# Dense products as pairs of 64-row tiles, in halves around the transposed scores

### What does this kernel compute?

```python
B, T, C, H = 8, 512, 256, 16            # D = 16 per head, HIDDEN = 768
def layernorm(x): return (x - mean(x)) / sqrt(var(x) + 1e-5)

def reference(x, qkv_w, qkv_b, proj_w, proj_b, w_gate, w_up, w_down):
    xn = layernorm(x)                                    # x: [8, 512, 256] f32
    q, k, v = split_heads(xn @ qkv_w + qkv_b)            # each [8, 16, 512, 16]
    attn = softmax(q @ k.T * 16 ** -0.5)                 # [8, 16, 512, 512]
    a = merge_heads(attn @ v) @ proj_w + proj_b
    wg, wu, wd = (w.astype(f32) / 127 for w in (w_gate, w_up, w_down))   # int32 in -127..127
    h = silu(xn @ wg.T) * (xn @ wu.T)                    # [8, 512, 768]
    return x + a + h @ wd.T
```

### Which lines change?

Every dense product of the rows after the first preparation is now made of matmuls on 64 rows. Two outputs are made side by side (up with gate of the same tile, q with k, or two halves of one chunk in two banks): in the first half of the work array rows 0 to 63 add their part to output 0 while rows 64 to 127 add theirs to output 1; in the second half the two are exchanged. The first half stands behind both score products at the end of a visit. The second stands in the next visit, behind the first transposed score product; for the long products (down, and q with k) it stands behind the score product that follows. TensorE waits for the last matmul of a first half before it begins the second. Banks are named in the table.

The draining also changes: ScalarE now takes up, xn, q, k and the transposed maxima out of PSUM whole, ScalarE and GpSimd split them from SBUF, and GpSimd multiplies gate by up. Loads and stores of `resid` are in two halves. The core of the diff:

```diff
 STEADY = [
-    (0, 0, "v", 0, 0),
-    (1, 0, "v", 1, 0), (1, 2, "up", 4, 0),
-    (2, 0, "gate", 5, 0), (2, 1, "max", 1, 0), (2, 2, "up", 5, 0),
-    (3, 0, "xn", 0, 1), (3, 2, "xn", 1, 1),
-    (4, 0, "proj", 0, -1), (4, 2, "proj", 1, -1),
-    (5, 0, "q", 0, 1),
-    (6, 0, "k", 0, 1), (6, 1, "max", 2, 0),
-    (7, 0, "q", 1, 1),
-    (8, 0, "k", 1, 1),
-    (9, 0, "down", 0, 0), (9, 2, "down", 1, 0),
-    (10, 1, "max", 3, 0), (10, 2, "down", 2, 0),
-    (11, 0, "gate", 0, 1), (11, 2, "down", 3, 0),
-    (12, 0, "up", 0, 1), (12, 2, "gate", 1, 1),
-    (13, 0, "up", 1, 1), (13, 2, "gate", 2, 1),
-    (14, 0, "up", 2, 1), (14, 1, "max", 0, 1), (14, 2, "gate", 3, 1),
-    (15, 0, "up", 3, 1), (15, 2, "gate", 4, 1),
+    (0, 0, "up", 4, 0, (2,)), (0, 0, "gate", 4, 0, (0,)),
+    (1, 0, "v", 1, 0, (1, 2)),
+    (2, 0, "up", 5, 0, (1,)), (2, 0, "gate", 5, 0, (0,)), (2, 1, "max", 1, 0, (2,)),
+    (3, 0, "xn", 0, 1, (1,)), (3, 0, "xn", 1, 1, (2,)),
+    (4, 0, "proj", 0, -1, (0, 1)),
+    (5, 0, "q", 0, 1, (1, 2)),
+    (6, 0, "k", 0, 1, (0, 1)), (6, 1, "max", 2, 0, (2,)),
+    (7, 0, "proj", 1, -1, (0, 1)),
+    (8, 0, "q", 1, 1, (2,)), (8, 0, "k", 1, 1, (0,)),
+    (9, 0, "down", 0, 0, (1, 2)),
+    (10, 0, "down", 1, 0, (0, 1)), (10, 1, "max", 3, 0, (2,)),
+    (11, 0, "up", 0, 1, (1,)), (11, 0, "gate", 0, 1, (0,)),
+    (12, 0, "up", 1, 1, (2,)), (12, 0, "gate", 1, 1, (1,)),
+    (13, 0, "up", 2, 1, (0,)), (13, 0, "gate", 2, 1, (2,)),
+    (14, 0, "up", 3, 1, (1,)), (14, 0, "gate", 3, 1, (0,)), (14, 1, "max", 0, 1, (2,)),
+    (15, 0, "v", 0, 1, (1, 2)),
 ]
-TAKEN_AT = {("v", 0): (0, 2)}
+TOGETHER = {("up", i): ("gate", i) for i in range(KH)} | {("q", 1): ("k", 1)}
...
-STATS_AT = ((4, 2), (5, 2), (6, 2), (7, 2))
-AVERAGE_AT = (9, 2)
+STATS_AT = ((5, 1), (6, 1), (7, 1), (10, 1))
+AVERAGE_AT = (10, 2)
+RESID_AT = ((8, 0), (9, 2))
 ROW1_STATS_AT = ((0, 0), (0, 1), (0, 2), (1, 0))
 ROW1_AVERAGE_AT = (1, 1)
-HIGH_DELAY = 2
+HIGH_DELAY = 5
 SLOTS = 3
-LEAVE, INVERT, DIVIDE, RETURN, HIGH, LOW = 2, 2, 2, 5, 6, 6
+LEAVE, INVERT, DIVIDE, RETURN, HIGH, LOW = 1, 2, 2, 4, 5, 5
...
         o_bank = ps("o_bank", [P, TOK])
-        dense = [ps(f"dense{i}", [P, TOK]) for i in range(DENSE_BANKS)]
+        dense = ps("dense", [P, CHUNK_BANKS, TOK])
...
-        def bank_of(row, chunk):
-            return dense[(count(Row(row.like, row.like), ALL, chunk) - 1) % DENSE_BANKS]
+        def bank_of(chunk):
+            banks = chunk[5]
+            if len(banks) == 1:
+                return dense[:, banks[0], :].rearrange("p (h n) -> p h n", h=2)
+            return dense[:, banks[0]:banks[1] + 1:banks[1] - banks[0], 0:TOK // 2]
...
+            def hidden_product(row, chunk):
+                m = chunk[3]
+                (up,) = [c for c in chunks_of(row.like) if c[2:4] == ("up", m)]
+                wait_freed(pool, row, up)
+                wait_freed(pool, row, chunk)
+                nc.gpsimd.tensor_tensor(gated[:, m % 2, :], gated[:, m % 2, :], hid[:, m % 2, :],
+                                        ALU.mult).then_inc(hid_product, 1)
             def hidden_low(row, chunk):
-                n = count(row, ("up",), chunk)
-                pool.wait_ge(dense_free, count(row, ALL, chunk))
-                pool.wait_ge(hid_high, n)
                 m = chunk[3]
-                nc.gpsimd.tensor_tensor(hid_t[1][:, m, :], hid[:, m % 2, :], hid_t[0][:, m, :].bitcast(F32),
+                pool.wait_ge(hid_high, number(row, "up", m))
+                nc.gpsimd.tensor_tensor(hid_t[1][:, m, :], gated[:, m % 2, :], hid_t[0][:, m, :].bitcast(F32),
                                         ALU.subtract).then_inc(hid_low, 1)
...
+            def split_into_low(chunk, n):
+                _, _, kind, i, _, _ = chunk
+                pool.wait_ge(split_high, n + 1)
+                if kind == "xn":
+                    high, low = xn_t[0][:, i, :], xn_t[1][:, i, :]
+                else:
+                    which = 0 if kind == "q" else 1
+                    high, low = (qk_parts[i][:, which, at, :] for at in (HIGH_AT[which], 1 - HIGH_AT[which]))
+                nc.gpsimd.tensor_tensor(low, whole[:, WHOLE_AT[kind, i], :], high.bitcast(F32),
+                                        ALU.subtract).then_inc(split_low, 1)
...
+                if kind in ("xn", "q", "k") and row.has(0):
+                    n = len(SPLITS) * row.at + SPLITS.index((kind, i))
+                    if len(SPLITS) * row.like + SPLITS.index((kind, i)) >= 2:
+                        act.wait_ge(split_low, n - 1)
+                    to = halves(whole[:, WHOLE_AT[kind, i], :])
+                    if kind == "xn":
+                        nc.scalar.activation(to, bank, ACT.Copy).then_inc(act_free, 1)
+                    else:
+                        which = 0 if kind == "q" else 1
+                        nc.scalar.activation(to, bank, ACT.Identity, bias=qk_bias[:, KC * which + i:KC * which + i + 1]
+                                             ).then_inc(act_free, 1)
...
+                elif kind == "up":
+                    if number(Row(row.like, row.like), kind, i) > 2:
+                        act.wait_ge(hid_product, number(row, kind, i) - 2)
+                    nc.scalar.activation(halves(hid[:, i % 2, :]), bank, ACT.Copy,
+                                         scale=0.5 * QUANT ** 3).then_inc(act_free, 1)
...
+            def split_into_high(row, chunk, n):
+                _, _, kind, i, _, _ = chunk
+                wait_freed(act, row, chunk)
+                if kind == "xn":
+                    high = xn_t[0][:, i, :]
+                else:
+                    which = 0 if kind == "q" else 1
+                    high = qk_parts[i][:, which, HIGH_AT[which], :]
+                    act.wait_ge(spread[i], 16 * SPREADS * (row.at + 1))
+                nc.scalar.activation(high, whole[:, WHOLE_AT[kind, i], :], ACT.Copy).then_inc(split_high, 1)
...
+            def half_product(spec, swap):
+                banks, stationary, moving, stages = spec
+                terms = [(ready if n == 0 else None, term) for ready, those in stages for n, term in enumerate(those)]
+                for n, (ready, (a, b, k)) in enumerate(terms):
+                    if ready is not None and swap == 0:
+                        pe.wait_ge(*ready)
+                    for r in range(2):
+                        h = (r + swap) % 2
+                        rows = slice(HALF * r, HALF * (r + 1))
+                        done = nc.tensor.matmul(banks[h], stationary(h, a, k)[rows], moving(h, b, k)[rows],
+                                                start=swap == 0 and n == 0, stop=swap == 1 and n == len(terms) - 1,
+                                                tile_position=(HALF * r, 0))
+                return done
...
+            def spec_of(row, chunk, exact):
+                _, _, kind, i, offset, _ = chunk
+                made = made_together(row, chunk)
+                if len(made) == 2:
+                    banks = [dense[:, c[5][0], :] for c in made]
+                else:
+                    banks = [dense[:, b, 0:TOK // 2] for b in chunk[5]]
+                if kind == "q" and i == 0:
+                    n = len(SPLITS) * row.at + SPLITS.index(("xn", 1)) + 1
+                    return (banks, lambda h, a, k: w_qkv[a][:, k, 0:P], lambda h, b, k: xn_t[b][:, k, tokens(h)],
+                            [((split_high, n), terms_of(((0, 0), (1, 0)), KC)),
+                             ((split_low, n), terms_of(((0, 1),), KC))])
+                if kind == "k":
+                    return (banks, lambda h, a, k: w_qkv[a][:, k, C + P * i:C + P * (i + 1)],
+                            lambda h, b, k: xn_t[b][:, k, tokens(h)], [(None, terms_of(SPLIT, KC))])
+                if kind == "q":
+                    return (banks, lambda h, a, k: w_qkv[a][:, k, C * h + P * i:C * h + P * (i + 1)],
+                            lambda h, b, k: xn_t[b][:, k, :], [(None, terms_of(SPLIT, KC))])
+                if kind == "v":
+                    return (banks, lambda h, a, k: xn_t[a][:, k, tile(2 * i + h)],
+                            lambda h, b, k: w_qkv[b][:, k, 2 * C:3 * C], [(None, terms_of(SPLIT, KC))])
+                if kind == "up":
+                    return (banks, lambda h, a, k: (w_u, w_g)[h][a][:, k, tile(i)], lambda h, b, k: xn_t[b][:, k, :],
+                            [(None, terms_of(STATIONARY_EXACT if exact else SPLIT, KC))])
+                if kind == "down":
+                    return (banks, lambda h, a, k: hid_t[a][:, k, tile(2 * i + h)], lambda h, b, k: w_d[b][:, k, :],
+                            [(None, terms_of(MOVING_EXACT if exact else SPLIT, KH))])
+                return (banks, lambda h, a, k: ot_parts[:, k, a, tile(2 * i + h)], lambda h, b, k: w_p[b][:, k, :],
+                        [(None, terms_of(SPLIT, KC))])
...
+            def begin_product(row, chunk, exact):
+                wait_banks(row, made_together(row, chunk))
```

(130 more changed lines are left out.)

379 lines of the change are left out of this document (204 added, 175 removed).

### Where does the old version spend its time?

How to read it: one execution, slowest core, us unless ns; L and a number is a source line. 1 busy time by engine, 2 the same in 40 slices (tenths; PEclk the granted TensorE clock), 3 DMA queues, 4 the chain that set the end, 5 groups by cost and what they waited for, 6 DMA issues and landing times.

```text
span 618.0 us, 10940 instructions
## 1 busy us (share of the span) xinstructions
PE 599.4 (97%) x3594; PEld 327.1 (53%) x3594; DVE 494.6 (80%) x652; ACT 372.3 (60%) x482; POOL 173.0 (28%) x181
## 2 busy tenths in 40 slices
PE   7888999999999999999999999999999999999896
PEld 6655445555555555555555455555555555554353
DVE  5898887788887887888877888878878788778752
ACT  3545765675566665766556655666657665566563
POOL 3215134220622224321342206222152212222210
PEclk9999999999999999999999999999999999999999
DMA  8680192114622176012822137221760118210201
GB/s 285 226 136 3 69 236 56 53 37 140 169 53 52 35 209 149 17 36 102 235 56 52 35 133 174 51 52 35 197 162 14 41 69 232 61 53 3 69 2 38
DMA packets 38364, 59.11 MB, mean 96 GB/s; under 512 B 6080, under 2 KB 21440, under 8 KB 38336
## 3 DMA queue, kind: packets, MB, share of 16 engines
q1 hardware_dynamic: 38336, 58.74, 35.1%
HBM read 37.23 MB, written 20.97 MB: 94 GB/s over the span
## 4 chain that ended last, share of the span: by engine, by line
PE 90%; DVE 5%; ACT 3%; issue 1%; DMA 0%; POOL 0%; DVEq 0%; ACTq 0%; POOLq 0%
PE dense L948 38%; PE o_bank L938 20%; PE st_bank L907 17%; PE s_bank L924 11%; DVE neg_max L705 2%; ACT probs L582 2%; PE dense L962 1%; PE dense L979 1%; DMA xn<-in_L_attn_x 0%; DVE gated L733 0%; DVE hid L741 0%; PE dense L1006 0%; ACT gated L621 0%; DVE w_gl L757 0%; ACT xn_th L590 0%
## 5 line engine op out<-in xcount | busy, mean ns | idle before, releaser
L582 ACT ACTIVATE probs<-st_bank 128x1024 f32<-128x1024 f32 x250 | 256.2, 1025 | 206.4 <-PE st_bank L907 202.5
L705 DVE TENSOR_REDUCE neg_max<-s_bank 128x2 f32<-128x1024 f32 x250 | 305.4, 1222 | 69.3 <-PE s_bank L924 67.2
L938 PE MATMUL o_bank<-probs,v_ones 128*32 128x512 f32 x1024 | 136.4, 604 | 0.1
L907 PE MATMUL st_bank<-q_stack,k_stack 50*128 50x512 f32 x500 | 125.0, 496 | 4.1 <-ACT probs L582 3.9
L517 POOL TENSOR_TENSOR hid_tl<-hid,hid_th 128x512 fp32r<-128x512 f32 x48 | 61.9, 1289 | 188.8 <-ACT hid_th L647 188.8
L907 PEld LDWEIGHTS st_bank<-q_stack,k_stack 50*128 50x128 f32 x500 | 46.6, 183 | 121.9 <-ACT probs L582 84.7
L924 PE MATMUL s_bank<-k_stack,q_stack 48*128 48x512 f32 x500 | 110.1, 436 | 0.7 <-DVE neg_max L705 0.7
L924 PEld LDWEIGHTS s_bank<-k_stack,q_stack 48*128 48x128 f32 x500 | 47.0, 185 | 23.1 <-DVE neg_max L705 20.8
L550 POOL TENSOR_TENSOR resid<-resid,p_bias 128x256 f32<-128x256 f32 x32 | 22.5, 735 | 101.5 <-DMA resid<-in_L_attn_x 101.5
L526 POOL TENSOR_TENSOR o_norm<-o_blocks,inv_sum 128x256 f32<-128x256 f32 x31 | 19.3, 621 | 93.7 <-DVE inv_sum L770 93.5
L938 PEld LDWEIGHTS o_bank<-probs,v_ones 128*32 128x32 f32 x1024 | 20.4, 108 | 45.8 <-issue 43.8
(11 more groups left out here) (120 smaller groups left out, 683.0 us busy)
## 6 DMA issues: line engine op xcount, KB each, us to landing
q_spread<-qk_parts SPq DMA_DIRECT2D x16, 512.0 KB, 3.2
k_spread<-qk_parts SPq DMA_DIRECT2D x16, 512.0 KB, 3.5
q_stack<-q_spread SPq DMA_DIRECT2D x64, 128.0 KB, 3.0
k_stack<-k_spread SPq DMA_DIRECT2D x64, 128.0 KB, 3.2
q_stack<-q_spread SPq DMA_DIRECT2D x64, 64.0 KB, 3.2
k_stack<-k_spread SPq DMA_DIRECT2D x64, 64.0 KB, 3.1
resid<-in_L_attn_x SPq DMA_DIRECT2D x8, 512.0 KB, 4.3
xn<-in_L_attn_x SPq DMA_DIRECT2D x7, 512.0 KB, 3.4
```

Source lines behind the costliest of these rows:

```text
L582: nc.scalar.activation(probs[:, s % 2, 2 * half:2 * half + 2, :], transposed_bank(row, s, half)[:, :, :], ACT.Exp, scale=SCALE).then_inc(e ...
L705: nc.vector.tensor_reduce(neg_max[:, g % 2, :, NT * pair + qt], score_bank(row, half)[:, :, :], AX_X, ALU.max, negate=True).then_inc(max_d ...
L907: done = nc.tensor.matmul(transposed_bank(row, s, half)[:, r, :], k_stack[rows, pair, P * kt:P * (kt + 1)], q_stack[rows, pair, :], start= ...
L938: done = nc.tensor.matmul(o_bank[32 * j:32 * (j + 1), :], v_ones[:, kt, 8 * (g // 2) + 2 * j + g % 2, :], probs[:, (s - 1) % 2, j, :], sta ...
```

### What were the times without the change?

| | |
|---|---|
| median of 3 runs | 620.43 us |
| profiled execution | 619.78 us |
| its span | 618.0 us |
| TensorE matmuls busy | 599.4 us (97%) |
| VectorE busy | 494.6 us (80%) |
| ScalarE busy | 372.3 us (60%) |
| GpSimd busy | 173.0 us (28%) |
| granted TensorE clock, 100 to 580 us | 1.00 |
| TensorE busy, 240 to 310 us | 69.97 of 70.00 us |
| ScalarE busy, 310 to 380 us | 42.95 of 70.00 us |

### Faster or slower?

Faster: a run takes 1.5% less time than it did.

The changed kernel takes 611.93 us (median of 4 runs, 610.91 to 613.42), beside 620.5 us for the kernel before on the same chip: a ratio of 0.9852, 95% interval 0.9805 to 0.9899. It is faster by 8.6 us (1.5%), where 24 us were forecast, and lies inside the range of 580 to 630 us. The time of the profiled execution is 611.8 us, its span 610.0 us.

A forecast was written before the change was run, and what follows sets the result against it. TensorE, busy without a gap through the steady rows, was taken to bound the kernel. From 620.4 us, less 42 for borders, plus 14 for exponential waits and 4 for the wait between halves: 596 us, range 580 to 630 us.

The forecast's parts named there:

- Pace of the pairs: Dense work in 64-row pairs: weight loads overlap, so a pair was expected to cost what one full matmul did, 0.235 us.
- The feared way to a slower kernel: 256-column pairs taking 0.16 us instead of 0.12 us: 120 per row would cost 5 us a row, kernel about 635 us.
- Size of the borders removed: Passing between 128-row and 64-row work around dense blocks: 0.3 to 0.4 us in 15 of 16 visits, 36 to 48 us.
- a wrong reading: Two score products taking 0.66 us, against 0.47 us at the dense pace, read as a cost of passing between 128-row and 64-row work.
- The waits that come back: TensorE waits set against the removed borders: 14 us in short visits, plus 4 us in the sum for the wait between halves.
- the exponential in six short visits per row: Visits with v, projection, q0, k0: 0.7 us of work leaves TensorE waiting some 0.3 us, 14 us over the kernel.
- the wait between halves: TensorE waiting between the two halves of dense work: may take a few us more, entered as 4 us.
- more work per row: ScalarE gets about 9 us more per row on 43 us, said to fit in a row of 69 us.
- Eight equal rows: Border saving of 0.3 to 0.4 us in 15 of 16 visits, counted over eight rows as 36 to 48 us.

### Why the direction was right and the size wrong

**The main cause.** The kernel became 8.6 us faster because dense products made of 64-row pairs no longer change the tiling of the array against the 64-row score products around them. With the same places, drains and waits but full-array matmuls, the kernel took 671.3 us instead of 611.9 us, and a steady row 78.1 us instead of 69.9 us: the shape is worth 8.2 us per row in this schedule. Part of that only pays for the schedule itself: at 72.2 us per row, the kernel before was 5.9 us faster than this schedule with full-array matmuls. Most of these 5.9 us should be the price of cutting each product into two blocks, at 0.3 us per block; this is argued, as no run parts the cut from the moved drains. The difference, 2.3 us in each of six steady rows, is the gain. The Trainium skill, on the page TensorEngine Tiling (Array Packing), section Key Properties, states that changing the tiling mode, not just the tile, drains the engine. The trace agrees that the change costs time: between a score product and a dense block the step is 0.44 us with full-array matmuls and 0.34 us with 64-row pairs. No run tells a drain from another cost that only comes with the change.

**Pace of the pairs: right.** The prediction held that a pair of 64-row matmuls costs what one full matmul did. Measured: 0.24 us per pair of 512 columns and 0.12 us per pair of 256. The feared way to a slower kernel, 0.16 us for the short pairs, did not come; the 635 us given for it lay outside the stated range of 580 to 630 us.

**Size of the borders removed: nearly right, in part by luck.** Forecast: 0.3 to 0.4 us around 15 dense blocks per row, 42 us, or 5.25 us per row. Measured with full-array matmuls in the new schedule: 0.3 us per block. With both new waits taken away instead (half the columns in each exponential, no exchange and no wait between the halves) a row took 67.4 us instead of 72.2 us, so the borders gave about 4.8 us. But half of the forecast came from a wrong reading: two score products took 0.66 us where 0.47 us were expected, and these 0.19 us were booked as a cost of passing between the shapes. With pairs throughout, a score product still takes 0.34 us to the next instruction. What filled the gap was a cost not in the forecast, the step from a score product into a full-array block (0.1 us longer than into pairs).

**The waits that come back: a little short.** Forecast: 14 us for the exponential in six short visits per row and 4 us for the wait between halves, together 2.25 us per row. Measured: halving the exponential alone gave 1.3 us per row, dropping the exchange and its wait alone 0.3 us, both together 2.56 us. They were taken as two separate terms; they stand one behind the other. While the transposed scores come late for want of an exponential, the wait between halves is over by the time it is asked for; when they come early, that wait is what TensorE meets. ScalarE got about 6 us more work per row, not 9, which entered no term. Net per steady row the forecast was 3.0 us and the result is 2.3 us, which over six rows is about 4 of the missing 16 us.

**Eight equal rows: the step that failed.** The prediction took the gain of a steady row eight times and gave the start, the first row and the last row no term of their own. In the trace these stretches lost 5.9 us together (3.7 us before the first probs product, 2.6 us in the last row, against gains of 0.2 us in the first row and 0.1 us in the tail), where two rows of gain, 6 us, had been counted: 12 of the missing 16 us.

About 8 of these 12 us have nothing to do with the clock. The first row ran at full clock and gained 0.2 us where a steady row gains 2.3 us: TensorE was idle in it for 5.2 us, before the change for 1.6 us. It waited 2.5 us for the normalised rows of the next batch row, where it had waited 1.0 us, and four times for an exponential, 2.7 us in all. In the last row it was idle for 6.1 us, before for 3.9 us. At the start the wait for the row maxima before 41 us grew from 0.9 to 1.5 us, and between there and the first probs product stand waits of 0.8 and 1.0 us instead of one of 0.9 us.

The rest is the clock. Two stretches of the profiled execution ran with TensorE at the lower of its two levels for most of the time: a granted clock of 0.62 from 42 to 46 us, behind the wait of 1.5 us, and of 0.51 from 589 to 596 us, behind waits of 1.0 and 0.5 us for an exponential and a load. Their price is read beside an execution of the variant with no exchange and no wait between the halves, which kept 1.00 in both. From the first of twelve dense matmuls to the score product behind them the changed kernel took 4.54 us (41.99 to 46.53 us), the variant 2.98 us (41.75 to 44.73 us); three visits of the last row took 7.96 us (589.24 to 597.20 us) against 5.79 us (587.46 to 593.25 us). That is 3.7 us together. Time and clock also go together between executions: with all three waits filled by small transposes the kernel took a median of 607.96 us, and 607.3 and 607.5 us in the two executions at full clock. The kernel before stood at 0.997 to 1.000 in nearly every execution. The Trainium skill, on the page TensorE: Matmul & The Clock Gate, section What's actually happening, says that the gate is set by how busy the engine has been recently. The trace agrees as far as that every fall looked at stood behind a stretch with waits; the converse isn't so, as the execution of that variant had the same waits of 1.5, 1.0 and 0.5 us and no fall behind them.

**Why the last row waits more.** The kernel before had four separate down products to spread through visits 9 to 11 of the last row. The changed one makes them two at a time in visits 9 and 10, so that from visit 11 on nothing stands between the score products there, and the wait for the last row maxima (a load of 1.7 us in the chain of waits, with the transpose, copies and issue before it) lies open. This is read from the two timelines; no run put the down products back.

**What stays open.** The waits of the first row and of the start were not taken away in any run, so what each costs is not known; at full clock, about 2 us (5.9 less 3.7) would still be lost at the ends against the kernel before. Whether the transposes keep the clock up is not settled: all four executions with three waits filled had a higher mean clock (0.992 to 1.000) than the four of the changed kernel (0.982 to 0.991), but their medians of 607.96 and 611.93 us differ by less than the two intervals allow, and a variant without any transpose also reached 0.999 once.

### What carries over to other kernels?

Where small row-tiled matmuls alternate with full ones, making the full ones out of tiles of the same height costs no pace and saves the borders, about 0.3 us for each block here; but a schedule that cuts the blocks in two for it can cost more than it saves (78.1 against 72.2 us per row with full matmuls). A new wait should be priced together with the one behind it: taken away singly they gave 0.3 and 1.3 us per row, together 2.6 us. And a gain read from steady rows should be given to the steady rows only, with the first and last row looked at by themselves: waits that a steady row covers lie open there (5.2 us of idle TensorE in the first row here).

### What did the runs show of the hardware?

The step behind a late product was itself longer. With full pace on both sides, the second half started 0.32 us behind the transposed scores both with and without its own semaphore wait, and 0.24 us once the scores were no longer late. So the extra 0.1 us followed the late product to the one behind it.

The place of the clock's fall is not fixed by the waits. It lay at 42 and 589 us in the changed kernel, at 64 us with two waits filled, at 64, 556 and 584 us with half exponentials and nothing filled, and at 560 us with three waits filled and also without exchange and nothing filled. Executions of one program differed too, with mean clocks from 0.983 to 0.999 and times from 613.3 to 607.3 us for the kernel with two waits filled.
